# Routing of a top-2 expert layer: constants drawn in the phase before, gates stored beside the token rows, token numbers inverted in one pass

## The diff under test

- `RoutingConstants` holds the constants. GpSimd draws them in the projection phase, behind the first tile's root, and VectorE waits for none of them in the routing.
- Each row of `x_rows` grows from 512 to 516 numbers. The four added ones (`terms`) are the two gates and, twice, the rank of the best expert; one DMA writes them for all tokens during the routing, and the first gather waits for it.
- The inversion handles token numbers alone: 46 columns in place of 92. The token numbers are multiplied in by VectorE, in place of the gates, and not by GpSimd. Both operands are now of the type fp32r, where the products were fp32, so that each needs one instruction in place of two.
- VectorE computes the gates of each slot from the gathered terms with three small instructions (`gates`).
- The one-hot tables have rooms of their own, away from the gathered rows.

```diff
 BANK = 512
 EPS = 1e-5
 LOWEST = -3.0e38
+TERMS = 4
...
@@ -1507,7 +1509,7 @@
                     sp.wait_ge(b_added, n + 1)
                     sp.dma_start(out[n * P:(n + 1) * P, :], x_res[:, n, :]).then_inc(out_stored, 16)
                     sp.wait_ge(y_normed, n + 1)
-                    sp.dma_start(x_rows[n * P:(n + 1) * P, :], y_norm[n % 2][:, :]).then_inc(norm_stored[n % 2], 16)
+                    sp.dma_start(x_rows[n * P:(n + 1) * P, 0:M], y_norm[n % 2][:, :]).then_inc(norm_stored[n % 2], 16)
                     load_expert(n + 2)
                 sp.wait_ge(expert_in, 16 * EXPERTS)
                 sp.wait_ge(out_stored, 16 * TILES)
@@ -1990,23 +1992,78 @@
 
                 place(LAST, 0)
                 place(LAST, 1)
-                for n in range(TILES):
+                root_of_y(0)
+                pool.wait_ge(out_ready, QUARTERS * GROUPS)
+                pool.wait_ge(wp_lo, MC)
+                constants.draw(pool)
+                for n in range(1, TILES):
                     root_of_y(n)
 
-        return raw
...
+
+    def draw(self, pool):
+        T, E = self.T, self.E
+        for e in range(E):
+            pool.memset(self.rank[:, :, e:e + 1], float(E - e))
+        for u in self.upto:
+            pool.memset(u[:, 0:self.HEAD, :], 0.0)
+        for j in range(self.PER_EXPERT):
+            pool.memset(self.thresholds[:, j:j + 1], float(self.GROUP * j))
+        pool.memset(self.ones[:, :], 1.0).then_inc(self.drawn, 1)
+        pool.memset(self.lower[:, :, :], 1.0).then_inc(self.drawn, 1)
+        pool.iota(self.counting[:, :], [[1, P]], base=0, channel_multiplier=0).then_inc(self.drawn, 1)
+        pool.iota(self.token_i[:, :], [[P, T]], base=1, channel_multiplier=1).then_inc(self.drawn, 1)
+        pool.iota(self.dump_i[:, :], [[P, self.HALVES]], base=T * P + 1, channel_multiplier=1).then_inc(self.drawn, 1)
+        pool.wait_ge(self.drawn, 5)
+        pool.affine_select(out=self.above[:, :], in_=self.ones[:, :], compare_op=ALU.is_gt, fill=0.0, base=0,
+                           pattern=[[1, P]], channel_multiplier=-1)
+        pool.affine_select(out=self.lower[:, :, :], in_=self.lower[:, :, :], compare_op=ALU.is_gt, fill=0.0, base=0,
+                           pattern=[[1, E], [-1, E]], channel_multiplier=0)
+        pool.tensor_copy(self.lanes[:, :], self.counting[:, :])
+        pool.tensor_copy(self.token[:, :], self.token_i[:, :])
+        pool.tensor_copy(self.dump[:, :], self.dump_i[:, :])
 
 
 class Routing:
...
-
-    def constants(self, pool):
-        T, E = self.T, self.E
-        for e in range(E):
-            pool.memset(self.rank[:, :, e:e + 1], float(E - e)).then_inc(self.ranked, 1)
-        for u in self.upto:
-            pool.memset(u[:, 0:self.HEAD, :], 0.0).then_inc(self.ranked, 1)
-        pool.memset(self.ones[:, :], 1.0).then_inc(self.drawn, 1)
-        pool.memset(self.lower[:, :, :], 1.0).then_inc(self.drawn, 1)
-        pool.wait_ge(self.drawn, 2)
-        pool.affine_select(out=self.above[:, :], in_=self.ones[:, :], compare_op=ALU.is_gt, fill=0.0, base=0,
-                           pattern=[[1, P]], channel_multiplier=-1).then_inc(self.constant, 1)
-        pool.affine_select(out=self.lower[:, :, :], in_=self.lower[:, :, :], compare_op=ALU.is_gt, fill=0.0, base=0,
-                           pattern=[[1, E], [-1, E]], channel_multiplier=0).then_inc(self.constant, 1)
-        pool.iota(self.counting[:, :], [[1, P]], base=0, channel_multiplier=0).then_inc(self.drawn, 1)
-        pool.iota(self.token_i[:, :], [[P, T]], base=1, channel_multiplier=1).then_inc(self.drawn, 1)
-        pool.iota(self.dump_i[:, :], [[P, self.HALVES]], base=T * P + 1, channel_multiplier=1).then_inc(self.drawn, 1)
-        pool.wait_ge(self.drawn, 5)
-        pool.tensor_copy(self.lanes[:, :], self.counting[:, :]).then_inc(self.constant, 1)
-        pool.tensor_copy(self.token[:, :], self.token_i[:, :]).then_inc(self.constant, 1)
-        pool.tensor_copy(self.dump[:, :], self.dump_i[:, :]).then_inc(self.constant, 1)
-        for j in range(self.PER_EXPERT):
-            pool.memset(self.thresholds[:, j:j + 1], float(self.GROUP * j)).then_inc(self.constant, 1)
-
...
@@ -2118,27 +2132,16 @@
 
     def invert(self, pe, bank):
         T, C = self.T, self.COLUMNS
-        pe.wait_ge(self.tokens_put, 1)
-        pe.wait_ge(self.gates_put, 1)
+        pe.wait_ge(self.ids_ready, 1)
         for n in range(2 * T):
             if n % self.AT_ONCE == 0:
                 pe.wait_ge(self.low_ready, n // self.AT_ONCE + 1)
-            hot = self.low_hot[n // self.AT_ONCE]
-            done = pe.matmul(bank[:, 0:2 * C], hot[:, n % self.AT_ONCE, :].bitcast(F32),
-                             self.load[:, n, :, :].rearrange("p a c -> p (a c)"), start=n == 0, stop=n == 2 * T - 1)
+            done = pe.matmul(bank[:, 0:C], self.low_hot[n // self.AT_ONCE][:, n % self.AT_ONCE, :], self.ids[n // T][:, n % T, :],
+                             start=n == 0, stop=n == 2 * T - 1)
         done.then_inc(self.inverted, 1)
-
-    def put_tokens(self, pool):
-        T, C = self.T, self.COLUMNS
-        pool.wait_ge(self.gates_put, 1)
-        for i in range(2):
-            hot = self.load[:, i * T:(i + 1) * T, 0, :]
-            done = pool.tensor_tensor(hot, hot, self.token[:, :].unsqueeze(2).to_broadcast([P, T, C]), ALU.mult)
-        done.then_inc(self.tokens_put, 1)
 
...
@@ -2161,6 +2164,8 @@
                 dve.wait_ge(step, 6)
                 scores = self.rest
         dve.tensor_tensor(self.gap[:, :], top[1][:, :], top[0][:, :], ALU.subtract).then_inc(self.gap_ready, 1)
+        dve.tensor_copy(self.terms[:, :, 2:TERMS], self.best[0][:, :].unsqueeze(2).to_broadcast([P, self.T, TERMS - 2])
+                        ).then_inc(self.terms_made, 1)
 
     def order(self, dve, bank):
         T, E, HEAD, step, upto = self.T, self.E, self.HEAD, self.step, self.upto
@@ -2170,19 +2175,18 @@
         dve.tensor_reduce(self.row_count[:, :], upto[0][:, HEAD:, :].rearrange("p t e -> p e t"), AX_X,
                           ALU.add).then_inc(self.rows_counted, 1)
         for s in range(4):
+            if s == 2:
+                dve.wait_ge(self.second_ready, 1)
+                dve.tensor_scalar(self.total[:, :], self.second[:, :], 1.0, None, ALU.add).then_inc(step, 1)
+                dve.wait_ge(step, 15)
+                dve.reciprocal(self.terms[:, :, 0], self.total[:, :]).then_inc(step, 1)
+                dve.wait_ge(step, 16)
+                dve.tensor_tensor(self.terms[:, :, 1], self.second[:, :], self.terms[:, :, 0],
+                                  ALU.mult).then_inc(self.terms_made, 1)
             of, to = upto[s % 2], upto[1 - s % 2]
             dve.tensor_tensor(to[:, HEAD:, :], of[:, HEAD:, :], of[:, HEAD - 2 ** s:HEAD + T - 2 ** s, :],
                               ALU.add).then_inc(step, 1)
-            dve.wait_ge(step, 13 + s)
-        dve.wait_ge(self.second_ready, 1)
-        dve.tensor_scalar(self.total[:, :], self.second[:, :], 1.0, None, ALU.add).then_inc(step, 1)
-        dve.wait_ge(step, 17)
-        dve.reciprocal(self.weight[:, 0, :], self.total[:, :]).then_inc(step, 1)
-        dve.wait_ge(step, 18)
-        dve.tensor_tensor(self.weight[:, 1, :], self.second[:, :], self.weight[:, 0, :],
-                          ALU.mult).then_inc(self.weighed, 1)
-
-        dve.wait_ge(self.constant, self.constants_made())
+            dve.wait_ge(step, 13 + s if s < 2 else 15 + s)
         dve.wait_ge(self.all_counted, 1)
         dve.tensor_copy(self.sums[:, :, :], bank[:, 0:2 * E].rearrange("p (a e) -> p a e", a=2)).then_inc(step, 1)
         dve.wait_ge(step, 19)
@@ -2230,18 +2234,19 @@
         dve.wait_ge(step, 35)
 
     def mark(self, dve):
-        T, C, step = self.T, self.COLUMNS, self.step
-        dve.tensor_tensor(self.load[:, :, 0, :], self.column[:, :].unsqueeze(2).to_broadcast([P, 2 * T, C]),
+        T, C = self.T, self.COLUMNS
+        dve.tensor_tensor(self.hot[:, :, :], self.column[:, :].unsqueeze(2).to_broadcast([P, 2 * T, C]),
                           self.lanes[:, 0:C].unsqueeze(1).to_broadcast([P, 2 * T, C]),
                           ALU.is_equal).then_inc(self.column_ready, 1)
         dve.wait_ge(self.column_ready, 1)
-        dve.wait_ge(self.weighed, 1)
-        dve.tensor_tensor(self.load[:, :, 1, :], self.load[:, :, 0, :],
-                          self.weight[:, :, :].rearrange("p a t -> p (a t)").unsqueeze(2).to_broadcast([P, 2 * T, C]),
-                          ALU.mult).then_inc(self.gates_put, 1)
+        for i in range(2):
+            half = slice(i * T, (i + 1) * T)
+            done = dve.tensor_tensor(self.ids[i][:, :, :], self.hot[:, half, :],
+                                     self.token[:, :].unsqueeze(2).to_broadcast([P, T, C]), ALU.mult)
+        done.then_inc(self.ids_ready, 1)
         A = self.AT_ONCE
         for r, hot in enumerate(self.low_hot):
```

(172 more changed lines are left out.)

## What the kernel has to compute

```python
scores = xf @ gate_w.T + gate_b + bias            # 2048 x 8
top_scores, top_idx = jax.lax.top_k(scores, 2)
gates = jax.nn.softmax(top_scores, axis=-1)
comb = jnp.sum(one_hot(top_idx, 8) * gates[..., None], axis=1)
h = silu(jnp.einsum('td,ehd->teh', xf, w1) + b1)  # hidden size 352
y = jnp.einsum('teh,edh->ted', h, w2) + b2
x = x + jnp.einsum('td,te->td', y, comb)
```

## Baseline

| what | us |
|---|---|
| median of three runs | 2455.87 (2453.86 to 2456.26) |
| the profiled execution, its own time | 2457.36 |
| span of its trace | 2455.7 |
| last logits written (VectorE) | 2179.03 |
| first instruction of routing on VectorE | 2182.12 |
| inversion on TensorE | 2201.33 to 2215.3 |
| turning of the first gathered rows | 2222.12 |

### Its profile

One profiled execution on the slowest core, in us unless ns is written; L12 is line 12 of the kernel. 1 busy time (PEld: TensorE's weight loads), 2 busy tenths in 40 slices (PEclk: granted clock), 3 DMA queues, 4 the chain that ended last, 5 costly groups with the idle time before them and its releaser, 6 DMA issues. The chain is left out here.

```text
span 2455.7 us, 43469 instructions
## 1 busy us (share of the span) xinstructions
PE 2320.4 (94%) x13811; PEld 1995.9 (81%) x13811; DVE 1546.6 (63%) x3997; ACT 1156.2 (47%) x2256; POOL 1123.3 (46%) x961
## 2 busy tenths in 40 slices
PE   6999969999999999999999999979998999868997
PEld 5888857888888888888888888768887888657986
DVE  6555545666666666666666666654444766766664
ACT  4333334555555555555555555543332344315764
POOL 3444435666656665666666665500000111125775
PEclk9999989999999999999999999989999999968999
DMA  4433351222222222222222222465552000624665
GB/s 144 131 120 111 117 163 52 91 90 78 78 85 94 80 78 78 91 90 78 78 87 94 78 78 79 136 187 140 151 139 86 23 2 6 259 89 86 112 114 84
DMA packets 212747, 242.71 MB, mean 99 GB/s; under 512 B 11200, under 2 KB 162752, under 8 KB 211392
## 3 DMA queue, kind: packets, MB, share of 16 engines
q1 hardware_dynamic: 202368, 217.59, 27.8%
q0 software_dynamic: 10304, 24.12, 5.7%
HBM read 153.39 MB, written 88.28 MB: 98 GB/s over the span
## 5 line engine op out<-in xcount | busy, mean ns | idle before, releaser
L907 DVE TENSOR_REDUCE a_k_ms<-a_k_sq 128x4 f32<-128x512 f32 x512 | 344.3, 683 | 137.3 <-ACT a_k_sq L837 135.6
L837 ACT ACTIVATE a_k_sq<-a_ps_keys 128x512 f32<-128x512 f32 x516 | 308.0, 597 | 255.0 <-PE a_ps_keys L23 200.9
L21 PE MATMUL a_ps_keys<-a_wk_hi,a_ctx_t_hi 128*128 128x512 f32 x1024 | 411.1, 402 | 4.7 <-ACT a_k_sq L837 4.7
L23 PE MATMUL a_ps_keys<-a_wk_hi,a_ctx_t_lo 128*128 128x512 f32 x1024 | 405.4, 396 | 0.0
L22 PE MATMUL a_ps_keys<-a_wk_lo,a_ctx_t_hi 128*128 128x512 f32 x1024 | 403.5, 394 | 0.0
L1064 POOL TENSOR_TENSOR a_k_rstd<-a_k_var,all_minus_half 128x16 f32<-128x16 f32 x128 | 372.1, 2907 | 10.4
L1043 POOL TENSOR_TENSOR a_q_lo<-a_q_in,a_q_hi 128x1024 fp32r<-128x1024 f32 x64 | 161.2, 2519 | 260.1 <-DVE a_q_hi L951 260.1
L21 PEld LDWEIGHTS a_ps_keys<-a_wk_hi,a_ctx_t_hi 128*128 128x128 f32 x1024 | 192.8, 188 | 46.0 <-issue 5.1
L23 PEld LDWEIGHTS a_ps_keys<-a_wk_hi,a_ctx_t_lo 128*128 128x128 f32 x1024 | 192.4, 188 | 46.3
L22 PEld LDWEIGHTS a_ps_keys<-a_wk_lo,a_ctx_t_hi 128*128 128x128 f32 x1024 | 193.9, 189 | 40.2
L849 ACT ACTIVATE kept_x_res<-a_ps_turn 128x512 f32<-128x512 f32 x128 | 74.9, 585 | 238.5 <-PE a_ps_turn L810 238.5
(11 more groups left out here) (318 smaller groups left out, 6641.9 us busy)
## 6 DMA issues: line engine op xcount, KB each, us to landing
scores_scratch<-q_staged SPq DMA_DIRECT2D x64, 512.0 KB, 4.1
a_q_in<-scores_scratch SPq DMA_DIRECT2D x64, 512.0 KB, 3.3
values_scratch<-kept_x_res SPq DMA_DIRECT2D x64, 512.0 KB, 3.0
ahead_u_in<-values_scratch SPq DMA_DIRECT2D x64, 512.0 KB, 5.1
a_ctx_t_in<-in_ctx_t SPq DMA_DIRECT2D x64, 258.0 KB, 3.5
a_rows_in<-in_ctx_rows SPq DMA_DIRECT2D x64, 256.0 KB, 3.2
all_raw<-in_experts SPq DMA_DIRECT2D x8, 1473.5 KB, 11.4
q_x_in<-in_x SPq DMA_DIRECT2D x8, 512.0 KB, 5.6
```

The costliest lines, as they stand in the source:

```text
L21: pe.matmul(out, left_hi, right_hi, start=first, stop=False)
L23: return pe.matmul(out, left_lo, right_hi, start=False, stop=last)
L837: act.activation(k_sq[place][:, :], ps_keys[place][:, :], ACT.Square, scale=float(P) ** -0.5).then_inc(keys_squared, 1)
L907: dve.tensor_reduce(out, k_sq[place][:, :].rearrange("p (h d) -> p h d", h=4), AX_X, ALU.add).then_inc(keys_summed, 1)
```

## Measured

Run time stayed within half a per cent, down by 0.35%.

| | us |
|---|---|
| before, median of 5 runs | 2455.09 (2453.48 to 2456.26) |
| after, median of 5 runs | 2445.80 (2443.43 to 2451.33) |
| ratio after / before | 0.9965, 95% interval 0.9953 to 0.9976 |
| the profiled execution of after | 2451.33, span 2449.6 |

The kernel is faster by 0.35%, some 8.6 us by the ratio and 9.3 by the medians. The profiled execution is the slowest of its five. 3.0 us of that had come before the routing: the last logits are written at 2182.05 where they were at 2179.03. Two kernels of the experiments run the same instructions up to there as the kernel before or after it, and had them at 2176.09 and 2177.14, so this part is a spread between executions and not the change's. The profiled execution also has the lowest mean granted clock of the five, 0.970 where the other four have 0.974. From here on, times are counted from the last logits.

What follows compares the result with a forecast made beforehand. Bound by a chain through the routing: slots wait for the gather, the gather for the inversion. 1.8 - 0.2 + 3.6 + 8.1 = 13.3, less 0.5 given back: 2455.9 - 12.8 = 2443.1 us; predicted 2443.0, range 2440.0 to 2447.5.

Steps and rivals of the forecast that it cites:

- Constants drawn ahead: Start of the routing: VectorE, held by GpSimd until 2182.12, could start with GpSimd's own first instruction at 2180.34; 1.8 us less.
- this drawing and for the longer rows: In the projection: 0.5 us given back from the gain for GpSimd's drawing and longer rows.
- The copy that lays the best expert's rank beside the gates: In the routing: the copy of the terms adds perhaps 0.2 us.
- GpSimd's multiply: Ahead of the inversion: the 4.70 us multiply goes, TensorE starts at 2197.7 in place of 2201.3; 3.6 us less.
- The inversion: On TensorE: 13.98 us for 64 instructions becomes 7.0 for 32, or about 4.7 if quicker; 7.0 to 9.3 less, middle 8.1.
- The slots: Long stretch of the experts: TensorE busy all 180 us, VectorE 127, so three small gate instructions a slot stay off the path.
- The clock: First slot: the clock was low there, and a shorter inversion could keep it low longer, for some 3 us.
- The strongest way to end slower: Expert slots: gathering 2064-byte rows makes GpSimd or the queues slower than TensorE, about 2480 us; slower overall had chance 0.04.

## Review

### Why the time came out as it did, and where the prediction was right or wrong

**The main cause.** The change is worth 8.6 us by the ratio (0.9965 of 2455; the interval reaches 2.8 us to each side) because the chain from the last logits to the turning of the first gathered rows is 12.4 us shorter, and 2.4 us of it is lost again in 20 slots of the experts. That would leave 10.0, and the 1.4 us between is less than the interval reaches. The profiled execution lost 1.6 us in the first two slots to a longer wait and a fall of the clock; what the others lost there is not known. The largest part of the gain is the inversion on TensorE: 14.00 us to its result before, 7.03 after. With its products read as fp32 again, at the new width of 46 columns, it took 13.87 us and the kernel 2454.78, which is no faster than before (ratio 0.9995, 0.9986 to 1.0005).

**Time and range.** 2443.0 us was forecast (its sum gives 2443.1), within 2440.0 to 2447.5; 2445.80 was measured. The direction and the mechanism of the gain were right, but the gain was put at 12.8 us where it is 8.6 to 9.3: one term was mis-sized by 1.1 us, and a cost of 2.4 us in the slots is missing from the sum. The range held since it was wide enough for both.

**Constants drawn ahead: forecast 1.8 us, measured 2.05.** VectorE had been idle for 3.10 us until GpSimd had written the constants, and is idle for 1.05, until the phase begins. The forecast was read from GpSimd's own first instruction of the phase, which came 1.31 us after the last logits. The time on GpSimd moved into the projection (2116.85 to 2120.07 us), where it cost at most 0.3: from the last product of the self-attention to the last logits it was 70.4 us before and 70.7 after. The forecast had held back 0.5 us for this drawing and for the longer rows. The copy that lays the best expert's rank beside the gates was put at 0.2 us. It put off VectorE's next instruction by 0.08, and the whole stretch to the one-hot table is 10.93 us, and was 10.96.

**GpSimd's multiply: forecast 3.6 us, measured 3.5.** GpSimd's multiply of 4.70 us stood ahead of the first product. The sum was right, since it took the start of the products as the end of VectorE's own multiply plus one table of 1.22 us. What it calls the multiply is two things, however. With the token numbers multiplied by GpSimd again in the new kernel, the products started 1.87 us later and the kernel took 2447.74 us; the other 1.6 is that no multiply of the gates stands ahead of the token numbers any more.

**The inversion: forecast 7.0 to 9.3 us less with 8.1 as the middle, measured 7.0 less.** This term was mis-sized by 1.1 us. The prediction left open that a single-pass product might be quicker than 0.22 us, so that VectorE's tables of 1.22 us for eight would feed it. It is not: 32 products took 7.01 us, 0.219 each, and 64 took 13.87 and 13.98, 0.217 and 0.218 each. A row of the kernel before spoke for this, though not for the single-pass type: the last eight-column products of the router's logits went at 3.42 us for 16 at the low clock, 0.214 each.

```profile
2175.20 3.42 PE L1624 MATMUL s_ps_o<-s_gate_sb,s_yt_sb 128*128 128x8 f32 x16
```

With 8, 46 or 92 columns, an instruction has nearly the same price there (0.214, 0.217, 0.218 us), so its columns do not set it. The load of its 128 x 128 weights is what all of them share, but no run here measured that load alone.

**The slots: forecast unchanged, measured 0.12 us longer each.** This is the step that failed: the sum has no term for the 20 slots in which TensorE is the limit. The prediction asked whether VectorE's three instructions a slot for the gates would reach the path, and rightly found that they would not: VectorE had room. The loss comes from another side. The rows of 516 numbers need 64 bytes a partition more of SBUF, and the operands placed behind them (the turned rows and the hidden layer's result, not the experts' weights) lie 64 bytes further on. With that the hidden layer's products start 0.1187 us apart in place of 0.1143, and 20 slots take 186.88 us in place of 184.50. With 64 unused bytes put into the kernel before, 20 slots took 187.16 us and the kernel 1.0012 of its time (1.0003 to 1.0022). With the gathered rows placed behind the operands in the new kernel, which puts the operands 16,384 bytes lower than before the change, 20 slots took 184.50 us again and the kernel 0.9953 of the time before (0.9937 to 0.9970). That the place is the cause is shown from both sides; which of the operands it is, and why 64 bytes matter where 16,384 do not, is open.

**The clock: a doubt of 3 us, and the traces show 1.6 in these slots.** The prediction feared that a shorter inversion would keep the clock low for longer. In the kernel after it rose sooner, counted from the turning of slot 0 (6.6 us, where it was 8.2). But the first slot, now quicker, left TensorE waiting 2.30 us for the next rows' low parts, where it had been 1.71, and the clock fell again for 3.4 us, which is 1.7 us of work. The shorter inversion does not decide this. With the gathered rows placed behind the operands, the rise came after 7.2 us, the wait was 2.08 us and the clock fell as well. With the token numbers multiplied by GpSimd, and the same short inversion, the rise came after 8.7 us, the wait was 1.71 us and the clock stayed up, as it did with the products as fp32 (8.6 and 1.71 us). The Trainium skill says that the moment at which the clock changes depends on the execution (TensorE: Matmul & The Clock Gate, What's actually happening). The traces agree: these rises differ by 2.1 us among three kernels with the same inversion and the same slots, and in earlier, unchanged phases the clock fell for single stretches of 3.4 us in one trace and not in the other, as in the kernel after from 1652.7 us. How often slot 1 is hit in executions that were not profiled is open.

**The strongest way to end slower,** GpSimd or the queues as the limit of a slot by rows of 2064 bytes, with about 2480 us as the outcome, did not come: GpSimd's time to issue a gather has a median of 1.93 us and had 1.92, and landing took 4.5 us in both. The small DMA that writes the gates and ranks beside the rows landed 4.4 us after its issue at 2188.8 us, 14 us ahead of the first gather.

### What to carry to other kernels

Where a phase starts with a chain through several engines, each link's price can be read off as the distance between two starts in the chain, and a change that removes links gives what those distances say: the constants, the copy and GpSimd's multiply came out within 0.3 us each here. With 8 to 92 columns, full weights and the low clock, a product cost by the instruction and not by the column (0.214 to 0.219 us each), so a type that needs one instruction in place of two halved the inversion. When a change alters the size of a buffer, compare the start-to-start time of the long loop's products as well, even where their instructions are the same; in this kernel, placing the buffer that grew behind the operands of the loop gave the slots their time back, though the kernel's own time was not separated from that of the kernel after (ratios 0.9953 and 0.9965, with intervals that overlap).

### What was not expected of the hardware

- The place of operands in SBUF changed the pace of TensorE's products at the full clock. A shift of 64 bytes took the 256-column products from 0.1143 to 0.1189 us from start to start, and the 512-column ones from 0.240 to 0.238, so that a slot went from 9.225 to 9.358 us; with a shift of 16,384 bytes the slot stayed at 9.225.
- Identical instructions up to the last logits took 2179.03 and 2176.09 us in two profiled executions, and 2182.05 and 2177.14 in two others: a spread of 3 to 5 us between executions of the same work, which no change behind it can cause.
